# Cross-attention: normalised rows a tile at a time, routing in smaller pieces, table load and last bias moved

## What was changed

Eight edits in one stage. The normalised rows of a batch are written one tile behind head 0 and one behind head 2, not both behind head 1. The choice is cut into five pieces, the weights into four, the slots into five; the first eight tiles' ranks move from step 21 to step 20, the pieces are set over steps 19 to 29, and ACT's two exponentials of the routing scores move with them. Behind each root but the last, ACT takes an exponential of one column. POOL adds the last batch's output bias in step 30 and not in step 29.

```diff
-    GOES = {21: (0, 8), 28: (8, FIRST_TILES)}
-    RANKED = {21: 3, 28: 1}
+    GOES = {20: (0, 8), 28: (8, FIRST_TILES)}
+    RANKED = {20: 3, 28: 2}
...
                         pool.dma_start(table_sb[:, 0:FIRST_STEPS, :], ...).then_inc(table_loaded, DMA)
+                        add_out_bias(B - 1)
...
-                    if batch_at(s, 1) is not None and batch_at(s, 1) + 1 < B:
+                    if batch_at(s, 1) is not None and batch_at(s, 1) + 2 < B:
                         add_out_bias(batch_at(s, 1) + 1)
...
                     act.activation(std[:, :], mv[:, :, 1], ACT.Sqrt, bias=eps[:, :]).then_inc(std_done, 1)
+                    if b < B - 1:
+
+                        act.activation(one[:, :], eps[:, :], ACT.Exp)
...
-                        if s == 24 and hh == 1:
-                            score_exp(21)
-                        if s == 29 and hh == 0:
+                        if s == 23 and hh == 1:
+                            score_exp(20)
+                        if s == 29 and hh == 1:
                             score_exp(28)
...
-                def hidden(b):
-                    dve.wait_ge(std_done, b + 1)
-                    dve.reciprocal(rstd[:, :], std[:, :]).then_inc(rstd_done, 1)
-                    dve.wait_ge(rstd_done, b + 1)
-                    for t in range(2):
+                def hidden(b, tiles=(0, 1)):
+                    if 0 in tiles:
+                        dve.wait_ge(std_done, b + 1)
+                        dve.reciprocal(rstd[:, :], std[:, :]).then_inc(rstd_done, 1)
+                        dve.wait_ge(rstd_done, b + 1)
+                    for t in tiles:
...
-                        if s in (13, 21) and hh % 2 == 0:
-                            choose((s - 13) // 4, (s - 13) // 4 + 2, hh // 2)
-                        if (s, hh) == (24, 3):
-                            weights(21, 0)
+                        if s == 13:
+                            if hh == 0:
+                                choose(0, 2, 0)
+                                choose(0, 2, 1)
+                            elif hh == 2:
+                                choose(0, 2, 2)
+                                choose(0, 2, 3)
+                            elif hh == 3:
+                                choose(0, 2, 4)
+                        if s == 21 and hh % 2 == 0:
+                            slots(20, 1 + hh // 2)
+                        if (s, hh) == (22, 1):
+                            slots(20, 3)
+                        if (s, hh) == (22, 3):
+                            slots(20, 4)
+                        if s == 24 and hh % 2 == 1:
+                            weights(20, hh // 2)
                         if (s, hh) == (25, 0):
-                            weights(21, 1)
-                        if (s, hh) == (25, 1):
-                            weights(21, 2)
-                        if s == 29 and hh:
-                            weights(28, hh - 1)
+                            weights(20, 2)
+                        if (s, hh) == (25, 2):
+                            weights(20, 3)
+                        if (s, hh) == (29, 0):
+                            slots(28, 3)
+                            slots(28, 4)
+                        if (s, hh) == (29, 2):
+                            weights(28, 0)
+                            weights(28, 1)
+                        if (s, hh) == (29, 3):
+                            weights(28, 2)
+                            weights(28, 3)
...
-                        if hh == 1 and batch_at(s, 2) is not None:
-                            hidden(batch_at(s, 2))
+                        if hh % 2 == 0 and batch_at(s, 2) is not None:
+                            hidden(batch_at(s, 2), (hh // 2,))
...
-                        if (s, hh) == (21, 3):
-                            slots(21, 0)
-                        if (s, hh) == (22, 3):
-                            slots(21, 1)
-                        if s == 23 and hh % 2 == 1:
-                            slots(21, 2 + hh // 2)
-                        if s == 28 and hh:
-                            slots(28, hh - 1)
+                        if s in (19, 27) and hh:
+                            choose((s - 11) // 4, (s - 11) // 4 + 2, hh - 1)
+                        if s in (20, 28) and hh < 2:
+                            choose((s - 12) // 4, (s - 12) // 4 + 2, hh + 3)
+                        if (s, hh) == (20, 3):
+                            slots(20, 0)
+                        if s == 28 and hh >= 2:
+                            slots(28, hh - 2)
...
-                    if s == 27:
-                        choose(4, 6)
                     if s == 28:
-                        slots(28, 3)
+                        slots(28, 2)
```

More of the change, by code:

```diff
@@ L1362, in cross_phase @@
         eps = c.sb("a_eps", [QR, 1])
+        one = c.sb("a_one", [QR, 1])
         std = c.sb("a_std", [QR, 2])
@@ L2013, in scores_done, with choose @@
                                       r_bias[:, :].unsqueeze(1).broadcast_to([QR, 2, EXPERTS]), ALU.add).then_inc(s_free, 1)
-                def choose(b0, b1, part=None):
+                def choose(b0, b1, part):
                     t0, n = 2 * b0, 2 * (b1 - b0)
@@ L2019, in choose @@
                     TE = [QR, n, EXPERTS]
-                    if part in (None, 0):
-                        best(t0, n, b1)
                     if part == 0:
[L2023 to L2043, removed]
+                        dve.wait_ge(s_free, s_at["route", b1 - 1] + 1)
@@ new lines, in choose @@
+                        then(dve.tensor_tensor(zb[:, 0:n, :], z[:, tiles, :], c_bias[:, :].unsqueeze(1).broadcast_to(TE), ALU.add))
+                        for t in range(n):
+                            last = dve.max(top[:, t, :], zb[:, t, :])
+                        then(last)
+                    elif part == 1:
+                        for t in range(n):
+                            last = dve.max_index(top_i[:, t, :], top[:, t, :], zb[:, t, :])
+                        then(last)
+                    elif part == 2:
+                        then(dve.tensor_copy(top_f[:, 0:n, :], top_i[:, 0:n, :]))
+                        for j in range(2):
+                            last = dve.tensor_tensor(pick[j][:, tiles, :], iota_e[:, 0:n, :], top_f[:, 0:n, j].unsqueeze(2).broadcast_to(TE), ALU.is_equal)
+                        then(last)
+                    elif part == 3:
+                        then(dve.tensor_tensor(mask[:, tiles, :], pick[0][:, tiles, :], pick[1][:, tiles, :], ALU.add))
+                    else:
+                        for t in range(t0, t0 + n):
+                            then(dve.tensor_tensor(before[:, t + 1, :], before[:, t, :], mask[:, t, :], ALU.add))
+                        dve.sem_inc(chosen, 1)
@@ L2070, in slots @@
                         then(dve.scalar_tensor_tensor(place_f[:, :, 0:n], lane_f[:, :, 0:n], float(SPOTS), spot_f[:, :, 0:n], ALU.mult, ALU.add))
-                    else:
+                    elif part == 3:
                         then(dve.tensor_copy(place[go][:, :, :], place_f[:, :, 0:n]))
                         then(dve.tensor_tensor(entry[go][:, :, :, 0], places["token"][:, t0:t1].unsqueeze(1).broadcast_to([QR, 2, n]), lane_f[:, :, 0:n], ALU.subtract))
+                    else:
                         then(dve.tensor_reduce(zmax[:, 0:n], z[:, t0:t1, :], AX.X, ALU.max))
@@ L2087, in weights @@
                         then(dve.tensor_tensor(zs[:, 0:n, :], e[:, 0:n, :], einv[:, 0:n].unsqueeze(2).broadcast_to(TE), ALU.mult))
[L2088 to L2091, removed]
+                    elif part in (1, 2):
+                        j = part - 1
+                        then(dve.tensor_tensor(prod[:, 0:n, :], zs[:, 0:n, :], pick[j][:, t0:t1, :], ALU.mult))
+                        then(dve.tensor_reduce(val[:, j, 0:n], prod[:, 0:n, :], AX.X, ALU.add))
                     else:
@@ L2151, in _ @@
                         dve.wait_ge(const_ready, 1)
-                    if s == 27:
-                        choose(4, 6)
                     if s == 28:
-                        slots(28, 3)
+                        slots(28, 2)
                 normalise(STEPS - 1)
-                choose(B - 2, B - 1)
+                for part in range(5):
+                    choose(B - 2, B - 1, part)
                 dve.sem_inc(w1_ready, HCH)
@@ L2169, in _ @@
                 scores_done(B - 1)
-                choose(B - 1, B)
+                for part in range(5):
+                    choose(B - 1, B, part)
                 dve.wait_ge(xhi_ready, 1)
```

## The program it belongs to

```python
# x (8, 224, 512), context (8, 750, 512), 16 heads of 32, 8 experts, 2 chosen
x = x + attn(layernorm(x))
q, k, v = layernorm(x) @ Wq + bq, split(ctx @ Wkv + bkv)
scores = einsum('bhqd,bhkd->bhqk', q, k) / sqrt(32) - slopes * |k - q - 526|
x = x + merge(softmax(scores) @ v) @ Wo + bo
h = layernorm(x)
s = h @ Wr.T + br                       # (tokens, 8)
w = softmax(s); idx = top_k(s + biases_N, 2)
val = w[idx] / sum(w[idx])
y = sum over the two experts of val * (silu(h @ W1a) * (h @ W1b)) @ W2
x = x + y
```

## Where the time went without the edit

| | |
|---|---|
| Time, median of 3 runs | 1849.83 us (1846.17 to 1850.52) |
| The profiled execution, its own time | 1846.46 us |
| Its span in the trace | 1844.8 us |
| Mean granted clock of PE | 0.967 of full speed |
| PE busy | 1698.4 us (92%) |
| DVE busy | 1074.9 us (58%) |
| ACT busy | 745.3 us (40%) |
| POOL busy | 760.3 us (41%) |

### Its profile

One profiled execution on the slowest core, in us unless ns is written; L12 is line 12 of the kernel. 1 busy time (PEld: TensorE's weight loads), 2 busy tenths in 40 slices (PEclk: granted clock), 3 DMA queues, 4 the chain that ended last, 5 costly groups with the idle time before them and its releaser, 6 DMA issues. The chain is left out here.

```text
span 1844.8 us, 34701 instructions
## 1 busy us (share of the span) xinstructions
PE 1698.4 (92%) x11064; PEld 1359.8 (74%) x11064; DVE 1074.9 (58%) x1893; ACT 745.3 (40%) x1332; POOL 760.3 (41%) x856
## 2 busy tenths in 40 slices
PE   6997999999999987989999999779999999999997
PEld 5886778777777766767777667567778787887775
DVE  5553455565555544777787888573563536445553
ACT  3223332433343333655555445522442424224441
POOL 3000223323323331888877647532451515115541
PEclk9998899999999997999999899989999999999999
DMA  7736555666665745998787667244673737446763
GB/s 228 231 131 171 156 171 171 178 175 172 178 175 160 202 129 130 187 203 170 164 171 163 143 134 187 67 129 120 219 222 113 224 114 225 112 137 199 235 231 91
DMA packets 211744, 309.77 MB, mean 168 GB/s; under 512 B 21728, under 2 KB 151344, under 8 KB 207136
## 3 DMA queue, kind: packets, MB, share of 16 engines
q1 hardware_dynamic: 186656, 223.90, 45.8%
q0 software_dynamic: 15472, 41.14, 10.2%
q10 hardware_dynamic: 9504, 43.26, 6.4%
HBM read 224.56 MB, written 83.66 MB: 167 GB/s over the span
## 5 line engine op out<-in xcount | busy, mean ns | idle before, releaser
L1966 DVE TENSOR_REDUCE a_part_max<-a_s_bank 112x1 f32<-112x500 f32 (+1 forms) x384 | 233.6, 669 | 59.7 <-PE a_s_bank L1701 54.9
L1866 ACT ACTIVATE a_prob<-a_st_bank 125x448 f32<-125x448 f32 x384 | 193.9, 547 | 103.5 <-PE a_st_bank L1720 92.0
L2615 DVE TENSOR_TENSOR e_u_sb<-e_u_bank,e_b_row 128x512 f32<-128x512 f32 x134 | 92.2, 688 | 225.0 <-PE e_u_bank L2380 223.0
L2378 PE MATMUL e_u_bank<-e_w_hi,e_xT_hi 128*128 128x512 f32 x536 | 213.6, 399 | 1.2 <-DVE e_w_lo L2608 0.4
L2380 PE MATMUL e_u_bank<-e_w_hi,e_xT_lo 128*128 128x512 f32 x536 | 210.3, 392 | 0.0
L2379 PE MATMUL e_u_bank<-e_w_lo,e_xT_hi 128*128 128x512 f32 x536 | 209.6, 391 | 0.0
L2538 POOL DMA_INDIRECT out<-l_rows,e_y_row x33 | 52.9, 1604 | 315.0 <-ACT l_rows L2492 161.6
L2439 ACT ACTIVATE e_g_hi<-e_g_bank 128x256 fp32r<-128x256 f32 x133 | 51.2, 385 | 311.2 <-PE e_g_bank L2387 299.8
L1569 POOL TENSOR_TENSOR a_part_sum<-a_prob 125x448 f32<-125x448 f32 x128 | 147.3, 1156 | 63.4 <-ACT a_prob L1866 63.2
L876 POOL TENSOR_TENSOR m_prob_sum<-m_prob 112x224 f32<-112x224 f32 x128 | 85.3, 672 | 171.1 <-ACT m_prob L1084 170.6
L1573 POOL TENSOR_TENSOR a_part_sum<-a_part_sum,a_prob 125x448 f32<-125x448 f32 x100 | 116.4, 1164 | 14.4
(11 more groups left out here) (388 smaller groups left out, 4368.3 us busy)
## 6 DMA issues: line engine op xcount, KB each, us to landing
e_w_raw<-L_ffn_Wl SPq DMA_DIRECT2D x96, 512.0 KB, 8.9
e_b_row<-L_ffn_bl ACTq DMA_DIRECT2D x33, 1024.0 KB, 6.0
k<-m_kt_hi SPq DMA_DIRECT2D x48, 250.0 KB, 3.3
k<-m_kt_lo SPq DMA_DIRECT2D x48, 250.0 KB, 4.3
m_c_in<-ctx POOLq DMA_DIRECT2D x12, 896.0 KB, 6.5
m_q_st<-q SPq DMA_DIRECT2D x96, 112.0 KB, 3.1
m_k_st<-k SPq DMA_DIRECT2D x96, 112.0 KB, 3.0
v<-m_cv SPq DMA_DIRECT2D x48, 224.0 KB
```

Source lines behind the costliest of these rows:

```text
L1866: act.activation(prob[s % 2][:, hh, 2 * u:2 * u + 2, :], st_bank[n % SB][0:CR, 0:2 * S].rearrange("p (e q) -> p e q", e=2), ACT.Exp).then_ ...
L1966: dve.tensor_reduce(out, scores, AX.X, ALU.max).then_inc(s_free, 1)
L2378: pe.matmul(out, xT_hi[:, slot, k, :], w_h, start=(k == 0), stop=False)
L2615: dve.tensor_tensor(u_sb[:, q % 2, :, :], u_bank[q % 2][:, :].rearrange("p (h n) -> p h n", h=2), b1_row[:, slot, :, HC * q:HC * q + HC], ...
```

## Forecast, written ahead of the run

The prediction took TensorE as nearly always busy in cross-attention, losing time in short waits. Rows 5.5, table load 1.5, routing 4, clock 1.5 and last bias zero made 12.5 us off 1849.8: 1837 us, range 1827 to 1848.

## On the chip

The kernel needs nearly the same time, 0.42% less.

| | before | after |
|---|---|---|
| Time, median of 8 runs each, in turns | 1847.81 us (1842.56 to 1852.91) | 1840.60 us (1833.47 to 1842.26) |
| Ratio | | 0.9958, 95% interval 0.9939 to 0.9978 |
| The profiled execution's span | 1844.8 us | 1835.0 us |
| Mean granted clock | 0.967 | 0.970 |
| PE busy | 1698.4 us | 1692.5 us |

The waits of PE between 560 and 1230 us after the change come first (total us, times, longest us). They answer to the earlier trace rows: the wait for the score maxima has hardly shrunk, the one for a_prob before the transposed scores has gone and left three short waits for the query rows, and waits for the row maximum (5.3 us in 8 before) and for POOL's split have grown.

A forecast was written before the change was run, and what follows sets the result against it.

The forecast's parts named there:

- The rows in two pieces: Cross-attention stage: with row tiles behind the first and third heads, score banks cover each piece, saving 5.5 of 7.4 us waiting.
- the table load: Start of the step after each root: moving the 1.28 us load was counted as 1.5 us gained from TensorE's waits.
- The clock: TensorE's value products in cross-attention: fewer waits were to keep the granted clock up, counted as 1.5 us gained.
- 0.3 us given back each time: Behind the root: load and extra exponential were to delay the query rows from 820.13 to 820.4 us, costing about 0.3 us.
- The routing in smaller pieces: Steps 19 to 29: spreading routing pieces was to save TensorE waiting despite added work in steps 19 and 20, 4 us net.
- way to slower: Steps 19, 20, 27: choices fill VectorE, three 2 us waits, half-clock value products, near 1856 us; chance of slower 0.06.
- The last bias: Step 30, GpSimd: moving the 2.53 us bias was to shift waiting from part sums to the split, gaining zero.

## Review

### Why the prediction was right, and which step of it missed

The forecast was 1837 us, 12.5 us below the 1849.8 us known then. The kernel came to 1840.6 us against 1847.8 us, 7.2 us faster: the direction and the range held, the size was too large by 5.3 us.

The main cause of the gain is a pair of edits in the cross-attention stage, the split of the normalised rows and the table load behind the root. Those two alone gave 1836.0 us against 1847.2 us of the kernel before beside it, a ratio of 0.9942 (0.9928 to 0.9956), while the whole change gave 0.9958. Neither does it by itself: the rows alone gave 0.9989 (0.9978 to 0.9999), the table load alone 0.9986 (0.9970 to 1.0002). The stage walks 32 steps, and four pairs of them, 6+7, 10+11, 14+15 and 18+19, carry a batch's rows and routing scores and no choice in the old order. In these the kernel before took 103.7 us, with the rows alone 106.6, with the table load alone 104.3, with both 95.9.

The traces, one of each kernel, give an account of the sum. From step 6 of the stage to the next stage the kernel before took 394.1 us, with rows and table load 383.1 us, with the last bias moved too 383.8 us, and with the routing pieces moved as well, the whole change, 385.7 us. So, taken in this order, the rows, the table load and the clock, 8.5 us in the prediction, were worth 11.0 us; the last bias, zero in it, cost 0.7 us; and the routing, 4 us of gain in it, cost 1.9 us. The last two differences are too small for the intervals of the times to confirm. These errors went in opposite directions, so that the total came nearer than its terms, which was luck.

Point by point:

- **The rows in two pieces, 5.5 us, and the table load, 1.5 us, added as two terms.** The prediction took it that with one tile of rows behind the first head and one behind the third the score banks cover each piece, whatever the table load does. Adding the two as independent was a step that missed: the first piece now met GpSimd's bias addition of 2.4 us. With the rows alone VectorE's tile took 2.64 us, was held through that addition and the next part sum, and PE waited 1.54 us, no less than the 1.46 us before. With the table load moved too, the tile took 1.27 us and PE's wait was 0.96 us. With the biases moved away in place of the table load it took 0.55 us, that wait was gone, and a pair of steps fell from 26.3 to 23.0 us, which shows that the hold was what spoilt the rows alone. The table load by itself gained nothing in these steps; added to the split rows it went with a shorter hold, 1.27 and not 2.64 us, and a shorter wait ahead of it, 0.4 and not 0.5 us. Why GpSimd's second operation went ahead of the waiting tile in one kernel and not in the other was not settled. The moment at which the tile starts does not decide it: begun 1.1 us into the bias addition it took 2.64 us with the rows alone, and 1.55 us in step 14 of the kernel with both edits.
- **The clock, 1.5 us.** The mechanism, that the granted clock falls behind such waits, was right and undersized. In step 10 of the kernel before, waits of 0.54 and 1.46 us were followed by transposes of 1.70 and a value product of 3.26 us, at a mean granted clock of 0.76 over 7 us. With the waits at 0.37 and 0.98 us these took 0.99 and 2.48 us at clock 1.00. That is 1.5 us in one step, against 0.65 us from the shorter waits. In the four pairs of steps together, rows and table load cut PE's idle time by 3.0 us and the time of the same products by 4.8 us.
- **Table load: 0.3 us given back each time.** That figure was right. The query rows start 1.82 us behind the root's start, not 1.53 us, and PE waits 0.37 to 0.39 us for them; the waits of 0.54 us for the exponentials behind them are gone. The 1.5 us counted for the load as a term of its own did not show: with the load alone moved, the stage from step 6 on took 394.4 us, not 394.1.
- **The routing in smaller pieces, 4 us net.** The prediction took it that VectorE's pieces of the choices, slots and weights, set over more steps, save more of PE's waiting in steps 21 to 29 than they add in steps 19 and 20. Wrong; this is the mis-sized term that made the forecast too large. Steps 22 and 23 did fall from 32.0 to 27.1 us against a kernel with the routing alone put back, but steps 19 and 20 rose from 22.9 to 28.7 us. What the prediction named as its way to slower did happen once: in step 20 PE waited 2.78 us for the maxima and the value product behind it took 4.68 us, not 2.48. The four small additions of the counts, the last piece of a choice, took 2.92 us in step 20, in the middle of a run of GpSimd's part sums, against 0.77 us in the old place, where GpSimd was idle. With the routing alone put back the kernel took 1837.1 us, 0.9952 of the kernel before (0.9939 to 0.9965), and the whole change 1840.6 us, 0.9958 (0.9939 to 0.9978), so the new places brought no gain that the runs show. What they would do without the other edits was not run.
- **The last bias, zero.** The prediction took it that moving GpSimd's addition for the last batch one step later only shifts PE's waiting. Near. The waits at the end were 2.56 and 1.62 us before and 1.34 and 3.94 us after, and behind the longer one the projection ran at a mean granted clock of 0.65. The end took 46.7 us, not 44.7. With the bias put back it took 45.7 us: the move accounts for about 0.9 of the 2.0 us. The rest came with the table load, which by itself made the end 46.2 us, with a wait of 3.82 us for the part sum. What step 30 gained from the early table load turned into waiting in front of GpSimd, as forecast, and into slow products behind it, which was not.

The Trainium skill, SBUF — State Buffer, "Who interferes with whom", says that a VectorE tensor_scalar can take the port pair that it shares with GpSimd, while a tensor_reduce on trn2 never contends. The traces agree: the tile of rows took 0.53 to 4.09 us, while all 384 maxima of the kernel before took 643 to 680 ns. It also says that whichever issues first holds the pair for its whole instruction: the tile of 0.55 us, begun 0.22 us ahead of a part sum, went with a sum of 1.33 us where others took 1.14 us. With the split rows alone the trace differs from that order: the tile stood from 881.22 us, the part sum began at 882.43 us, and the tile ended behind it, at 883.86 us.

### What to carry to other kernels

Before moving an operation, look at what every engine that can hold it does at the new place, not only at the engine that runs it: here a row tile cost 0.55 or 2.64 us by where GpSimd's bias addition stood. Test edits that touch the same wait together and alone: the two single gains add up to 0.25% (0.11% and 0.14%), and the pair gave 0.58%. Short waits of TensorE can be worth more than their length when slow-clock work follows them: here PE's idle time fell by 3.0 us, and the time of the same products by 4.8 us.

### What the runs showed of the hardware

- A VectorE tile that waits for GpSimd can be passed over when one GpSimd instruction ends and the next begins: with the split rows alone it took 2.64 us, through a bias addition and a part sum, and with the biases early 4.09 us in a run of four part sums that took 4.40 us together. The shortest tiles took 0.53 to 0.55 us.
- A table load between two ACT operations cost 1.28 us and nothing more that the trace shows: the root ended at 817.39 us, the load began at 817.40 and the next operation at 818.70 us.
- The granted clock's fall was not set by one wait's length alone: with waits of 0.54 and 1.47 us step 6 of the kernel before kept a value product of 2.48 us and a clock of 1.00, while step 10, with waits of 0.54 and 1.46 us, had one of 3.26 us and a clock of 0.94 over steps 10 and 11.
